# Layer-0 talking heads: mixing by a 32x32 operand on sixteen array tiles, with the mixed maps passed through memory

### What is the reference?

```python
attn = jnp.einsum('bhnd,bhmd->bhnm', q, k)
attn = jnp.einsum('bhnm,gh->bgnm', attn, proj_l_w) + proj_l_b[:, None, None]
attn = jax.nn.softmax(attn, axis=-1)
attn = jnp.einsum('bhnm,gh->bgnm', attn, proj_w_w) + proj_w_b[:, None, None]   # the mixing
eye = jnp.eye(N, dtype=attn.dtype)[None, None]
reaction = (H_CONST - 1) * jnp.einsum('bhnk,bhkm->bhnm', attn - eye, attn) + attn
attn = attn + lamb[None, :, None, None] * reaction
out = jnp.einsum('bhnm,bhmd->bhnd', attn, v)
out = jnp.transpose(out, (0, 2, 1, 3)).reshape(B, N, C)
return out @ proj_out_w.T + proj_out_b
```

### What does the change do?

The mixing operand becomes a constant 32x32 block, repeated for the four row groups of the array: rows and columns are head and key parity (24), one row carries the bias, and the rest is zero. The softmax is written as 48 groups of 32 values (two keys of 12 heads, a one for the bias, zeros), so that a transpose of four groups gives 128 partitions. Mixing is 24 matmuls on 32x32 tiles, twelve over 279 columns (row groups 0 to 2) and twelve over 93 (row group 3). ScalarE copies the result to `am`; SP stores it to memory in four transfers, waits for them, and loads it as `aT` with keys on partitions, even keys first. The transposes of the mixed map and the copy to `m_` are gone. The maps are applied one round later (image g-3), so that v, v1 and aT have one more buffer, and there is one more round at the end. Keys and v are laid in the same even-then-odd order, which takes two more copies of the turned input on ScalarE. The scores wait for the read of the last ones instead of the copy to `m_`.

```diff
-MC = 8
+NM = N + N % 2 + 2
...
+    HALF = NM // 2
+    NC, PC, ROW = HALF // 4, 3, 32
+    KEYS = N + 1
+    BIAS = 2 * H
...
+            @block.sync
+            def _(sp):
+                for j in range(B):
+                    sp.wait_ge(S["am"], j + 1)
+                    if j >= 3:
+                        sp.wait_ge(aT_in[j % 3], 16 * (j // 3))
+                    by_part = md[j % 3].rearrange("(r t x) -> r t x", r=2 * H, t=4)
+                    for t in range(4):
+                        sp.dma_start(by_part[:, t, :], am[j % 2][ROW * t:ROW * t + 2 * H].rearrange("p c n -> p (c n)"))\
+                          .then_inc(am_out[j % 2], 16)
+                    sp.wait_ge(am_out[j % 2], 64 * (j // 2 + 1))
+                    if j >= 3:
+                        sp.wait_ge(S["r_ps"], j - 2)
+                    sp.dma_start(aT[j % 3][:], md[j % 3].rearrange("(g m n) -> m g n", g=H, m=NM)).then_inc(aT_in[j % 3], 16)
...
-                    dve.tensor_tensor(p[u][:, 0:NC - 1, :, :].rearrange("p c g m -> p g c m"),
-                                      s_[u][:, :, 0:cut].rearrange("p g (c m) -> p g c m", m=MC),
-                                      over.unsqueeze(3).broadcast_to([N, H, NC - 1, MC]), ALU.mult)
+                    dve.tensor_tensor(p[u][:, 0:whole, 0:2 * H].rearrange("p x (h i) -> p h x i", i=2),
+                                      s_[u][:, :, 0:2 * whole].rearrange("p h (x i) -> p h x i", i=2),
+                                      over.unsqueeze(3).broadcast_to([N, H, whole, 2]), ALU.mult)
...
-                    if 0 <= g - 2 < B:
-                        reacted(g - 2)
+                    if 0 <= g - 3 < B:
+                        reacted(g - 3)
...
-                    if 0 <= g - 1 < B:
-                        act.wait_ge(S["m_ps"], g)
-                        for t in range(3):
-                            last = act.copy(m_[:].rearrange("p h (c m) -> p c h m", m=MC)[:, 4 * t:4 * t + 4],
-                                            slot_a[0:N, t * 512:t * 512 + 4 * R].rearrange("p (c h m) -> p c h m", h=H, m=MC))
-                        last.then_inc(S["m"], 1)
...
-                        act.wait_ge(S["aT_ps"], g)
-                        act.copy(aT[(g - 1) % 2][:].rearrange("p (t c) n -> p t (c n)", t=3), thirds(slot_b, N, N))\
-                           .then_inc(S["aT"], 1)
...
+                        act.wait_ge(S["mix_ps"], j + 1)
+                        if j >= 2:
+                            act.wait_ge(am_out[j % 2], 64 * (j // 2))
+                        act.copy(o[:, 0:3], slot_b.rearrange("p (t x) -> p t x", t=3)[:, :, 0:PC * N]
+                                 .rearrange("p t (c n) -> p t c n", n=N))
+                        act.copy(o[:, 3], slot_b.rearrange("p (t x) -> p t x", t=3)[:, :, PC * N:(PC + 1) * N]).then_inc(S["am"], 1)
...
+                            act.copy(by_half(xP0[m][:, s, :]), in_pairs(front_bank[:, 0:KEYS]))
+                            last = act.copy(by_half(xP1[m][0:D1, s, :]), in_pairs(front_bank[0:D1, N:N + KEYS]))
...
-                    if g >= 2:
-                        pe.wait_ge(S["m"], g - 1)
+                    if g >= 1:
+                        pe.wait_ge(S["s_sub"], g)
...
+                def mixed(i, t, c, n):
+                    k, o, at = slice(ROW * i, ROW * i + ROW), slice(ROW * t, ROW * t + ROW), (c * 512 + PC * N if i == 3 else i * 512)
+                    return pe.matmul(slot_b[o, at:at + n * N], mix[k, :],
+                                     c_[k, PC * t + c:PC * t + c + n, :].rearrange("p c n -> p (c n)"), start=True, stop=True)
...
+                        pe.wait_ge(aT_in[j % 3], 16 * (j // 3 + 1))
...
                         pe.wait_ge(S["c"], g)
-                        pe.wait_ge(S["s_sub"], min(g + 1, B))
-                        for c in range(NC):
-                            x = c // 4 * 512 + c % 4 * R
-                            mm = pe.matmul(slot_a[0:N, x:x + R], c_[:, c, :], mix[:], start=True, stop=True)
-                        mm.then_inc(S["m_ps"], 1)
+                        for t in range(4):
+                            for i in range(3):
+                                mm = mixed(i, t, 0, PC)
+                        mm.then_inc(S["mix_part"], 1)
...
-                        pe.wait_ge(S["m"], g)
-                        for h in range(H):
-                            x = h // 4 * 512 + h % 4 * N
-                            mm = pe.transpose(slot_b[0:N, x:x + N], m_[:, h, 0:N], G.ident[0:N, 0:N])
-                        mm.then_inc(S["aT_ps"], 1)
-                    if 0 <= g - 2 < B:
-                        pe.wait_ge(S["z"], g - 1)
-                        applied(lambda h: z[g % 2][:, h, :], aT[g % 2]).then_inc(S["r_ps"], 1)
+                        pe.wait_ge(S["mix_part"], g)
+                        for c in range(PC):
+                            for t in range(4):
+                                mm = mixed(3, t, c, 1)
+                        mm.then_inc(S["mix_ps"], 1)
+                    if 0 <= g - 3 < B:
+                        j = g - 3
+                        pe.wait_ge(S["z"], j + 1)
+                        applied(lambda h: z[j % 2][0:KEYS, h, :], aT[j % 3]).then_inc(S["r_ps"], 1)
...
-    mix = np.zeros((H * MC + 1, H, MC), np.float32)
-    for m in range(MC):
-        mix[m:H * MC:MC, :, m] = I["L0_attn_proj_w_w"].T
-    mix[H * MC] = np.repeat(I["L0_attn_proj_w_b"], MC).reshape(H, MC)
-    mix = mix.reshape(H * MC + 1, H * MC)
+    mix = np.zeros((4, 32, 32), np.float32)
+    for i in range(2):
+        mix[:, i:2 * H:2, i:2 * H:2] = I["L0_attn_proj_w_w"].T
+    mix[:, 2 * H, 0:2 * H] = np.repeat(I["L0_attn_proj_w_b"], 2)
+    mix = mix.reshape(128, 32)
```

More of the change, by code:

```diff
@@ L342, in __init__ @@
         self.lb = sb("l0_lb", [N, H])
-        self.mix = sb("l0_mixs", [H * MC + 1, H * MC])
-        self.lam, self.lamrow = sb("l0_lam", [128, H // 4]), sb("l0_lamrow", [N, D])
+        self.mix = sb("l0_mixs", [128, 32])
+        self.lam, self.lamrow = sb("l0_lam", [128, H // 4]), sb("l0_lamrow", [NM, D])
         self.wo, self.wob = sb("l0_wo", [128, H // 4, D]), sb("l0_wob", [N, D])
@@ L359, in load, with talking_attention @@
             sp.dma_start(dst, src).then_inc(self.weights_in, 16)
[L362 to L365, removed]
+def talking_attention(nc, G, W, md):
     C4 = H // 4
-    assert NC == H
+    HALF = NM // 2
+    NC, PC, ROW = HALF // 4, 3, 32
+    KEYS = N + 1
+    BIAS = 2 * H
+    assert NC == 4 * PC and KEYS % 2 == 0
     with ExitStack() as ctx:
@@ L370, in talking_attention @@
         names = ("ready", "dve_chain", "var", "rstd", "shift", "neg", "xn", "xyT_ps", "xyT", "f_ps", "f",
-                 "qs0", "qs1", "middle", "s_ps", "s_sub", "s_exp", "p", "c_ps", "c", "m_ps", "m", "aT_ps", "aT", "uT_ps", "uT",
+                 "qs0", "qs1", "middle", "s_ps", "s_sub", "s_exp", "p", "c_ps", "c", "mix_part", "mix_ps", "am", "uT_ps", "uT",
                  "u_ps", "v1", "z", "r_ps", "oT", "hb", "tail_ps", "tail", "yvar", "yrstd", "yneg", "yshift", "yn")
         S = {n: sem("l0_" + n) for n in names}
-        sems = list(S.values())
+        am_out = [sem(f"l0_am_out{i}") for i in range(2)]
+        aT_in = [sem(f"l0_aT_in{i}") for i in range(3)]
+        sems = list(S.values()) + am_out + aT_in
         wqk0, wqk1, wv0, wv1, wl0, wl1 = W.wqk0, W.wqk1, W.wv0, W.wv1, W.wl0, W.wl1
@@ L394, in _ @@
             def _(pool):
-                pool.memset(c_[R:R + 1, :, :], 1.0)
+                pool.memset(uT[:], 0.0)
                 for i in range(2):
                     pool.memset(xT1[i][:], 0.0)
+                    pool.memset(xP0[i][:], 0.0)
+                    pool.memset(xP1[i][:], 0.0)
             @block.vector
@@ L403, in _ @@
                 for i in range(2):
-                    dve.memset(p[i][:], 0.0)
+                    dve.memset(p[i][:, :, 0:BIAS], 0.0)
+                    dve.memset(p[i][:, :, BIAS:BIAS + 1], 1.0)
+                    dve.memset(p[i][:, :, BIAS + 1:ROW], 0.0)
                     dve.memset(yT1[i][D1:D1 + 1, :], 1.0)
@@ L418, in talking_attention @@
         in_three = lambda a: a.rearrange("p (t c) -> p t c", t=3)
-        FROM, TO = -6, B + 8
+        by_half = lambda a: a.rearrange("p (i x) -> p x i", i=2)[:, 0:KEYS // 2]
+        in_pairs = lambda a: a.rearrange("p (x i) -> p x i", i=2)
+        FROM, TO = -6, B + 9
         FRONTS = range(-2, B - 2)
-        TURNS = range(-4, B + 6)
-        TAILS = range(3, B + 7)
+        TURNS = range(-4, B + 7)
+        TAILS = range(4, B + 8)
         f_count = lambda g, i: 2 * (g + 2) + i + 1
         turn_count = lambda g: g + 5
-        tail_count = lambda g: g - 2
+        tail_count = lambda g: g - 3
         Y_AT = 2 * N
         with nc.Block() as block:
+            @block.sync
[12 more added lines that the diff above has]
+                    sp.dma_start(aT[j % 3][:], md[j % 3].rearrange("(g m n) -> m g n", g=H, m=NM)).then_inc(aT_in[j % 3], 16)
```

(115 more changed lines are left out.)

24 lines of the change are left out of this document (13 added, 11 removed).

### Where does the old version spend its time?

The page is one execution under the profiler, slowest core; times in us unless marked ns, Lnnn a source line. Parts: engine busy times, 40 slices in busy tenths (PEclk is TensorE's granted clock), DMA queues, the critical chain, the costliest instruction groups (busy, mean ns, idle before and its releaser), DMA issues. The chain is left out here.

```text
span 3129.3 us, 105165 instructions
## 1 busy us (share of the span) xinstructions
PE 2756.6 (88%) x44860; PEld 2561.8 (82%) x44860; DVE 2008.3 (64%) x5033; ACT 1346.4 (43%) x3306; POOL 619.9 (20%) x1014
## 2 busy tenths in 40 slices
PE   6689999999999756995599999899999999963998
PEld 6678888888888645995599999799999999953997
DVE  7466766666666464554388888677777777741333
ACT  5245555555555302442266666433333333301443
POOL 1112121212211124552011111000000000022553
PEclk9789999999999757998699999799999999956999
DMA  7300000000000026562111111221111111014553
GB/s 228 95 1 2 2 2 2 2 2 2 2 2 2 1 71 194 175 171 87 66 65 68 68 65 71 76 76 54 37 48 50 53 40 46 15 58 162 173 172 108
DMA packets 90558, 204.34 MB, mean 65 GB/s; under 512 B 12994, under 2 KB 52780, under 8 KB 87751
## 3 DMA queue, kind: packets, MB, share of 16 engines
q1 hardware_dynamic: 79729, 177.53, 17.2%
q0 software_dynamic: 10368, 20.10, 3.0%
HBM read 147.15 MB, written 51.91 MB: 64 GB/s over the span
## 5 line engine op out<-in xcount | busy, mean ns | idle before, releaser
L1714 PE MATMUL banks<-l_w 48*48 48x64 f32 x9216 | 290.2, 222 | 14.3 <-ACT l_w L1678 14.0
L1714 PEld LDWEIGHTS banks<-l_w 48*48 48x48 f32 x9216 | 280.3, 125 | 14.7 <-ACT l_w L1678 14.2
L1714 PE MATMUL banks<-l_g 48*48 48x64 f32 (+1 forms) x9216 | 277.5, 217 | 0.0
L1714 PEld LDWEIGHTS banks<-l_g 48*48 48x48 f32 x9216 | 264.2, 124 | 7.5 <-issue 4.1
L1062 ACT ACTIVATE f_hT<-banks,f_w1s 128x128 f32<-128x128 f32 x648 | 178.9, 376 | 202.4 <-PE banks L1088 202.4
L1651 DVE SCALAR_TENSOR_TENSOR l_g<-l_w,banks 128x384 f32<-128x384 f32 x384 | 211.5, 554 | 55.9 <-PE banks L1714 20.4
L1694 ACT ACTIVATE l_c<-l_w 128x384 f32<-128x384 f32 x320 | 163.8, 523 | 178.8 <-DVE l_w L1662 133.7
L1098 PE MATMUL banks<-f_w2s,f_hT 128*128 x1296 | 239.0, 335 | 0.0
L1098 PEld LDWEIGHTS banks<-f_w2s,f_hT 128*128 128x128 f32 x1296 | 207.7, 190 | 12.8
L479 DVE TENSOR_REDUCE l_nm<-banks 93x12 f32<-93x1116 f32 x64 | 84.3, 1316 | 191.8 <-PE banks L630 191.8
L1662 DVE SCALAR_TENSOR_TENSOR l_w<-banks,l_c 128x384 f32<-128x384 f32 x320 | 173.1, 556 | 32.2 <-PE banks L1714 11.7
(11 more groups left out here) (352 smaller groups left out, 6757.8 us busy)
## 6 DMA issues: line engine op xcount, KB each, us to landing
f_w1s<-f_w SPq DMA_DIRECT2D x108, 579.0 KB, 4.0
landmark_p<-l_p1T SPq DMA_DIRECT2D x64, 279.0 KB, 2.8
l_pT<-landmark_p SPq DMA_DIRECT2D x64, 279.0 KB, 2.8
landmark_w<-l_w SPq DMA_DIRECT2D x64, 195.0 KB, 3.1
l_wr<-landmark_w SPq DMA_DIRECT2D x64, 195.0 KB, 3.8
f_w2s<-f_w SPq DMA_DIRECT2D x16, 576.0 KB, 7.6
rows<-h SPq DMA_DIRECT2D x2, 4557.0 KB
pe_xa<-img SPq DMA_DIRECT2D x8, 1024.0 KB, 6.7
```

The lines of the kernel that those rows point to most:

```text
L1714: last = pe.matmul(out[k, q * LM + a:(q + 1) * LM], lhs[k, q, 0:LR], rhs[k, q, a:LM], start=(q == 0 and not onto), stop=True, skip_group_c ...
```

### How fast was the old version?

| | before |
|---|---|
| median of three runs | 3123.64 us |
| the profiled execution, its own time | 3131.12 us |
| its span | 3129.3 us |
| busy share of the span: PE, PEld, DVE, ACT, POOL | 88%, 82%, 64%, 43%, 20% |
| the same from 400 to 800 us, inside the stage: PE, DVE, ACT | 372.21, 271.60, 219.02 us of 400 |
| granted TensorE clock from 400 to 800 us | 1.00 of full speed |
| DMA share from 400 to 800 us | 0.01 |

### What happened to the run time?

Change in run time: -3.7%.

The changed kernel takes 3011.05 us (median of four runs, 3009.35 to 3021.27) against 3124.25 us in the same series; the ratio is 0.9633, with a 95% interval from 0.9607 to 0.966. (The two profiled executions differ by 120.6 us, because the one of the kernel before, at 3131.12 us, was longer than the median.)

The account below looks back on a forecast made before the run. The prediction took TensorE's order of work to bound the layer-0 rounds: 1.3 us a round kept, 83 us, less about 8 us for draining and memsets, gives 3049 us against 3124.25 measured before, range 3000 to 3110.

Parts of the forecast that it names:

- TensorE's order of work: Layer-0 attention rounds of 14.16 us: TensorE's queue bounds them, so work leaving it shortens the round until another chain binds.
- The price of the tiles: Mixing on TensorE: twelve matmuls of 279 columns 0.8 us, twelve of 93 some 0.7, replacing 3.3; about 1.8 freed a round.
- The forecast slower case: Mixing: 32x32 tiles overlap by only two, so it takes 4.4 us, 1.1 more than replaced; near 3190 us; slower 0.13.
- Where the gain stops: Second application: after 1.66 us of gain a round, TensorE waits there for z, which VectorE makes behind the softmax sums.
- what is kept of a round: Layer-0 rounds: of about 1.8 us freed on TensorE, 1.3 us a round is kept, 83 us in all.
- The longer drain and the memsets: End of the stage and setup: one more draining round and more memsets cost about 8 us.
- The way through memory: Mixed maps stored to memory and loaded back: nearly two rounds, some 20 us, are available; expected to fit, unseen.

### Why was the prediction right, and its size short?

The main cause of the 113 us is work taken out of TensorE's order in the layer-0 rounds, of which each serves one image and which alternate between projecting v for a pair of images (v rounds below) and projecting q and k. The change cut the mixing there from 2.19 us of matmuls and 1.15 us of transposes to 0.73 + 0.69 us, and a round that nothing disturbs went from 14.16 to 12.12 us on average. Of the 2.05 us that a pair of such rounds gained per round, 1.81 were TensorE's busy time (26.37 to 22.75 us in the pair) and 0.24 its idle time (1.96 to 1.48 us). When the old kernel had half of its mixing matmuls and two thirds of those transposes left out, and kept every copy and wait, TensorE's busy time fell by 1.64 us a round, its idle time stayed, the round fell by 1.62 us to 12.54, and the kernel's time by the ratio 0.9671, against 0.9633 for the change.

**What bounds the stage.** The prediction said TensorE's order of work, and that was right, in the old kernel and for what is left of the new one: twelve transposes of a constant, added to the changed kernel at the end of each round, where TensorE waits for nothing, lengthened each undisturbed round by the 0.99 us that they take.

**The price of the tiles.** The prediction allowed 0.8 us for twelve 32x32 matmuls of 279 columns and 0.7 us for twelve of 93, from what narrow matmuls on a quarter of the columns took before, and so 1.8 us a round freed; measured were 0.73 and 0.69 us, and 1.81 us of busy time freed. The forecast slower case, an overlap of two tiles only, did not come: one matmul of 279 columns by itself was estimated at 0.55 us, and twelve took 0.73.

The Trainium skill, "TensorE: Matmul & The Clock Gate", Part 3 (Packing small matmuls), says that matmuls on different 32x32 tiles run at the same time in the array. The trace agrees, with the 0.73 us just named.

**Where the gain stops.** The prediction said that the second application of the maps would then wait for its operand z, which VectorE makes behind the softmax sums. That was right: TensorE waits 1.02 us there in the rounds that project v and 0.20 us in the others, and the same twelve transposes, placed ahead of this wait, cost 0.07 and 0.72 us instead of 0.99. With z made ahead of the sums the rounds that project v fell from 11.81 to 11.17 us; the others went from 12.42 to 12.50, since TensorE's wait for ScalarE's copy of the application's output was the next bound there.

**The term that was mis-sized** is what is kept of a round, put at 1.3 us of the 1.8 freed. Undisturbed rounds gained 2.33 us (v) and 1.76 us (q and k), 2.04 on average. The prediction took the 1.66 us between z and the second application as a ceiling, then took another 0.36 off with no row for it. It read one round, of the kind that projects q and k; there the application did move by 1.59 us, from 7.92 to 6.33 us behind the row maximum (VectorE's reduction of the scores, once a round). A v round before and one after the change (row maximum, z, second application, copies to `aT`, the turned map, and to `oT`, the application's output; after the change the application is at 541.24):

```profile
622.39 1.32 DVE L479 TENSOR_REDUCE l_nm<-banks 93x12 f32<-93x1116 f32 x1 [2.80 <-PE banks L630]
628.23 0.35 DVE L517 TENSOR_TENSOR l_z<-banks,l_v 93x192 f32<-93x192 f32 x1 [0.26 <-PE banks L692]
630.27 0.67 PE L656 MATMUL banks<-l_aT,l_z 93*16 93x93 f32 x24
630.38 1.08 ACT L595 COPY l_aT<-banks 93x1116 f32<-93x1116 f32 x1 [1.10 <-PE banks L700]
631.36 0.39 ACT L599 COPY l_oT<-banks 128x279 f32<-128x279 f32 x1
```

```profile
535.34 1.32 DVE L504 TENSOR_REDUCE l_nm<-banks 93x12 f32<-93x1116 f32 x1 [2.28 <-PE banks L656]
540.84 0.34 DVE L541 TENSOR_TENSOR l_z<-banks,l_v 96x192 f32<-96x192 f32 x1
541.98 0.39 ACT L622 COPY l_oT<-banks 128x279 f32<-128x279 f32 x1 [0.54 <-PE banks L682]
```

Three things went beyond:

- In the v rounds z itself was made earlier, from 5.84 to 5.50 us behind the row maximum, since VectorE no longer waited there for a transpose of TensorE's (0.26 us idle before), and the application moved by 1.98 us.
- The old order had ScalarE's 1.08 us copy to `aT` between the second application and the copy of its output. Without it the output's copy starts 0.74 and 0.91 us after the application's start instead of 1.09, so 0.35 and 0.18 us more.
- The longer drain and the memsets were put at 8 us; outside the 63 intervals the kernel grew by 1.5 us.

Against these stands one cost that the prediction did not have: five v rounds in the middle of the stage, one in ten, took 13.45 us instead of 11.81, because TensorE's granted clock fell (0.74 of full speed over 6.6 us of one); some 8 us in all. That this is as much as the draining and the memsets did not cost is chance.

**The way through memory.** The prediction expected it to fit in about 20 us, unseen, and it did. The maps of the one image that was followed have some 19.5 us from the first store to their first use, the load's data had moved some 7 us after the stores began, and in the list of waits TensorE never waits for them. A round earlier the first use would have come at 609.05 (row maximum at 608.06 plus 0.99), a microsecond before the transfers fell silent: the added round covers a gap about that small in this round, and leaves some 12 us spare. The kernel was not tried without the added round.

### What carries over to other kernels?

Look for the queue that holds the round, and for the next wait on it: the time between an operand being ready and its use is the ceiling for a cut ahead of it as long as the operand does not come earlier too, and it is to be read in every kind of round. Here work added to an in-order engine cost its full time where the engine waits for nothing, and ahead of a wait about what went beyond the wait, so the place of an instruction counts as much as its length. To tell work from waits, compare the engine's busy and idle time in undisturbed rounds, and not the rounds alone. A copy that is removed can also free what stood behind it on its own engine.

### What did the hardware show that was not expected?

TensorE's clock fell in single rounds. The changed kernel's busy table through one such round and the round after it (granted clock ahead of the last two columns; the second application of the first round starts at 613.97):

```profile
608.10:614.90 6.80, 5.78 (x123) 4.20 (x122) 6.66 (x10) 5.27 (x11) 0.41 (x3) 1.00 0.24 56
614.90:621.50 6.60, 6.56 (x62) 6.02 (x60) 2.80 (x10) 2.23 (x9) 2.85 (x8) 0.74 0.58 134
621.50:633.90 12.40, 11.98 (x190) 10.07 (x191) 9.46 (x19) 6.67 (x17) 2.35 (x6) 1.00 0.17 41
```

Of 2.4 GHz it had 0.74 on average in the second stretch, part of it at the lower level of 1.2 GHz; ahead of that stretch stands TensorE's wait of 1.02 us for z. In finer stretches, the first of which begins with the second application, the clock holds at first and then is at the lower level, 0.50, while TensorE is busy nearly throughout:

```profile
613.97:615.50 1.53, 1.49 (x30) 1.13 (x31) 1.50 (x3) 0.93 (x5) 0.00 (x0) 1.00 0.32 75
616.00:618.50 2.50, 2.50 (x15) 2.37 (x15) 1.70 (x10) 0.09 (x1) 0.83 (x3) 0.50 0.39 110
```

Every lengthened round in the stage's middle was a v round, which has that wait. The two kernels with it had such rounds (five in the changed kernel, ten with the transposes at the round's end), and the kernels in which it was filled or gone had none there: with the transposes ahead of z, with z made early, and with the old order, whose v rounds had several shorter waits (0.74, 0.34 and 0.39 us, together more). In the changed kernel these rounds come regularly, every tenth, some 122.8 us apart, and with the transposes at the round's end mostly every sixth, some 81.9 us apart. That the wait lets the clock fall fits all five variants, but it is not shown by itself, since each variant also changed the length of the rounds; why only one v round in three to five is hit, and so regularly, stays open.

The Trainium skill, "TensorE: Matmul & The Clock Gate", the section on HAM oscillation, tells of a kernel whose waits between bursts of matmuls let the clock fall to half again and again. The trace agrees in kind: in the round shown the granted clock fell to half, 0.50.
